# Layer norm ahead of an attention: batch-norm statistics, one normalising pass, a memset in quarters, values projected between the keys

## The diff under test

Mean and variance come from `bn_stats` and `bn_aggr` on VectorE. ScalarE takes the root with the epsilon as its bias. VectorE inverts it, and subtracts the mean and scales in one `tensor_scalar` per tile. ScalarE neither squares nor scales. GpSimd's memset of `ks` becomes four: one at the start, three after the last normalised chunk. The first low half of the keys is taken between the chunks. TensorE projects the values of chunk j, and ScalarE stores them, two places behind its keys instead of after all keys.

```diff
         @block.gpsimd
         def _(pool):
+            pool.memset(ks[:, 0].bitcast(F32), 1.0).then_inc(g_const, 1)
             pool.memset(vs[:, :, :, GD:VCOL], 1.0).then_inc(g_const, 1)
-            pool.memset(ks[:].bitcast(F32), 1.0).then_inc(g_const, 1)
-            pool.wait_ge(g_const, 2)
+            pool.wait_ge(v_xn, CHUNKS)
+            for g in range(1, HGROUPS):
+                pool.memset(ks[:, g].bitcast(F32), 1.0).then_inc(g_const, 1)
+            pool.wait_ge(g_const, HGROUPS + 1)
...
-            def centered(j):
+            def moment(j):
                 dve.wait_ge(x_in[j], 16)
-                dve.tensor_reduce(mean[:, j], xin[:, j], AX.X, ALU.add).then_inc(v_sum, 1)
-                dve.wait_ge(v_sum, j + 1)
-                dve.tensor_scalar(mean[:, j], mean[:, j], 1.0 / DIM, None, ALU.mult).then_inc(v_mean, 1)
-                dve.wait_ge(v_mean, j + 1)
-                dve.tensor_tensor(xin[:, j], xin[:, j], mean[:, j].unsqueeze(2).broadcast_to(wide),
-                                  ALU.subtract).then_inc(v_xc, 1)
-
-            def variance(j):
-                dve.wait_ge(a_sq, j + 1)
-                dve.tensor_reduce(var[:, j], sq[:, j % 2], AX.X, ALU.add).then_inc(v_var, 1)
-                dve.wait_ge(v_var, j + 1)
-                dve.tensor_scalar(var[:, j], var[:, j], 1.0 / DIM, EPS, ALU.mult, ALU.add).then_inc(v_vareps, 1)
-
-            def inverse(j):
+                for t in range(BUFT):
+                    last = dve.bn_stats(stats[:, j, t], xin[:, j, t])
+                last.then_inc(v_stats, 1)
+                dve.wait_ge(v_stats, j + 1)
+                for t in range(BUFT):
+                    last = dve.bn_aggr(moments[:, j, t], stats[:, j, t])
+                last.then_inc(v_moments, 1)
+
+            def normalized(j):
                 dve.wait_ge(a_std, j + 1)
                 dve.reciprocal(rstd[:, j], std[:, j]).then_inc(v_rstd, 1)
+                dve.wait_ge(v_rstd, j + 1)
+                for t in range(BUFT):
+                    last = dve.tensor_scalar(xin[:, j, t], xin[:, j, t], moments[:, j, t, 0:1], rstd[:, j, t:t + 1],
+                                             ALU.subtract, ALU.mult)
+                last.then_inc(v_xn, 1)
...
-            for i in range(CHUNKS + 1):
-                for stage, j in ((variance, i - 1), (centered, i), (inverse, i - 1)):
-                    if 0 <= j < CHUNKS:
-                        stage(j)
-                if i == CHUNKS - 1:
-                    query_rows()
-            for c in range(TILES // BUFT):
+            def low_halves(c):
...
+            moment(0)
+            normalized(0)
+            moment(1)
+            for j in range(2, CHUNKS):
+                moment(j)
+                normalized(j - 1)
+                if j == 3:
+                    query_rows()
+                if j == 4:
+                    low_halves(0)
+            normalized(CHUNKS - 1)
+            for c in range(1, TILES // BUFT):
+                low_halves(c)
...
             def deviation(j):
-                act.wait_ge(v_vareps, j + 1)
-                act.activation(std[:, j], var[:, j], ACT.Sqrt).then_inc(a_std, 1)
-
-            def normalized(j):
-                act.wait_ge(v_rstd, j + 1)
-                for t in range(BUFT):
-                    last = act.activation(xin[:, j, t], xin[:, j, t], ACT.Copy, scale=rstd[:, j, t:t + 1])
-                last.then_inc(a_xn, 1)
+                act.wait_ge(v_const, 1)
+                act.wait_ge(v_moments, j + 1)
+                act.activation(std[:, j], moments[:, j, :, 1], ACT.Sqrt, bias=epsA[:, 0:1]).then_inc(a_std, 1)
...
+            for i in range(CHUNKS + VLAG):
+                for stage, j in ((deviation, i), (save_turned, i - 1), (high_halves, i - 2), (save_values, i - VLAG)):
+                    if 0 <= j < CHUNKS:
+                        stage(j)
...
+            def values(j):
+                if j == 0:
+                    return
+                if j == CHUNKS - 2:
+                    pe.wait_ge(v_qlo, 2)
+                for t in range(4 * (j - 1), 4 * j):
+                    last = pe.matmul(ps[:, VBANK[t // 4], t % 4 * P:(t % 4 + 1) * P], XT[:, t * P:(t + 1) * P],
+                                     w[:, 1, :], start=True, stop=True)
+                last.then_inc(p_v, 1)
+
+            for i in range(CHUNKS + VLAG):
+                for stage, j in ((turn, i), (project, i - 1), (values, i - VLAG)):
                     if 0 <= j < CHUNKS:
                         stage(j)
-            pe.wait_ge(v_qlo, 2)
-            for t in range(TILES):
...
```

More of the change, by code:

```diff
@@ L201, in stage_a @@
         xin = sb("xin", [P, CHUNKS, BUFT, DIM])
-        sq = sb("sq", [P, 2, BUFT, DIM])
-        mean = sb("mean", [P, CHUNKS, BUFT])
-        var = sb("var", [P, CHUNKS, BUFT])
+        stats = sb("stats", [P, CHUNKS, BUFT, 6])
+        moments = sb("moments", [P, CHUNKS, BUFT, 2])
+        epsA = sb("epsA", [P, 1])
         std = sb("std", [P, CHUNKS, BUFT])
@@ L216, in stage_a @@
         w_in, eye_in, cst_in = (sem(n) for n in ("wA_in", "eye_in", "cst_in"))
-        v_const, v_sum, v_mean, v_xc, a_sq, v_var, v_vareps, a_std, v_rstd, a_xn = (
-            sem(n) for n in ("v_constA", "v_sum", "v_mean", "v_xc", "a_sq", "v_var", "v_vareps", "a_std", "v_rstd", "a_xn"))
+        v_const, v_stats, v_moments, a_std, v_rstd, v_xn = (
+            sem(n) for n in ("v_constA", "v_stats", "v_moments", "a_std", "v_rstd", "v_xn"))
         p_xt, a_xt, p_q, a_qhi, v_qlo, p_k, a_khi, v_klo, p_v, a_v, g_const, a_ident = (
@@ L222, in stage_a @@
         block = ctx.enter_context(nc.Block())
-        OWNBANK, half = 4, DIM // 2
+        OWNBANK, half, VLAG = 4, DIM // 2, 3
         VBANK = (7, 4, 5, 6)
@@ L235, in _ @@
             for part in KEY_PARTS:
-                sp.wait_ge(g_const, 2)
+                sp.wait_ge(g_const, 1)
                 sp.wait_ge(*((a_khi, TILES // BUFT) if part[1] == 0 else (v_klo, TILES // BUFT)))
@@ L248, in _ @@
         def _(dve):
+            dve.memset(epsA[:], EPS).then_inc(v_const, 1)
             dve.memset(XS[half:, 0:1], 0.0).then_inc(v_const, 1)
-            wide = [P, BUFT, DIM]
-            def centered(j):
+            def moment(j):
                 dve.wait_ge(x_in[j], 16)
-                dve.tensor_reduce(mean[:, j], xin[:, j], AX.X, ALU.add).then_inc(v_sum, 1)
-                dve.wait_ge(v_sum, j + 1)
-                dve.tensor_scalar(mean[:, j], mean[:, j], 1.0 / DIM, None, ALU.mult).then_inc(v_mean, 1)
-                dve.wait_ge(v_mean, j + 1)
-                dve.tensor_tensor(xin[:, j], xin[:, j], mean[:, j].unsqueeze(2).broadcast_to(wide),
-                                  ALU.subtract).then_inc(v_xc, 1)
@@ L320, in save_turned @@
                 if j == 0:
-                    act.wait_ge(v_const, 1)
+                    act.wait_ge(v_const, 2)
                     act.activation(XQ[:], ps[:, OWNBANK, BUF - OWN:], ACT.Copy)
@@ L336, in high_halves, with save_values @@
                     act.activation(ksplit[0][:, (j - 1) * BANK:j * BANK], ps[:, j - 1, :], ACT.Copy).then_inc(a_khi, 1)
[L338 to L343, removed]
+            def save_values(j):
+                if j == 0:
+                    return
+                c = j - 1
                 act.wait_ge(p_v, c + 1)
@@ L350, in turn @@
             def turn(j):
-                pe.wait_ge(a_xn, j + 1)
+                pe.wait_ge(v_xn, j + 1)
                 for t in range(BUFT):
@@ L368, in _ @@
             pe.wait_ge(w_in, 64)
-            for i in range(CHUNKS + 1):
-                for stage, j in ((turn, i), (project, i - 1)):
+            def values(j):
+                if j == 0:
+                    return
+                if j == CHUNKS - 2:
[6 more added lines that the diff above has]
+                for stage, j in ((turn, i), (project, i - 1), (values, i - VLAG)):
                     if 0 <= j < CHUNKS:
                         stage(j)
-            pe.wait_ge(v_qlo, 2)
-            for t in range(TILES):
[L375 to L378, removed]
 def exp_users():
```

## The computation

```python
def _layernorm(x, axis=-1, eps=1e-05):
    m = jnp.mean(x, axis=axis, keepdims=True)
    v = jnp.var(x, axis=axis, keepdims=True)
    return (x - m) / jnp.sqrt(v + eps)
...
    x = L0_attn_x                      # 1 x 2048 x 128, float32
    xn = _layernorm(x, axis=-1)
    s = _L0_attn_ref(xn, L0_attn_Wv, L0_attn_Wk, L0_attn_Wq, L0_attn_Wo, L0_attn_bo)
    g = _silu(_L0_ffn_ref(xn, ...))
    x = x + s * g
    return x
...
    # _L0_attn_ref: 16 heads of 8
    values = (x @ Wv).reshape(n, s, h, d)
    keys = (x @ Wk).reshape(n, s, h, d)
    queries = (x @ Wq).reshape(n, s, h, d)
    energy = jnp.einsum('nqhd,nkhd->nqkh', queries, keys)
    attention = jax.nn.softmax(energy / np.sqrt(d).astype(np.float32), axis=2)
```

## The kernel as it stood

| what | value |
|---|---|
| time, median of 3 executions | 529.02 us (528.96 to 529.42) |
| span of the profiled execution, slowest of 8 cores | 528.1 us (cores 525.1 to 528.1) |
| mean granted TensorE clock of the cores | 0.975 to 0.986 of full speed |
| busy: PE, DVE, ACT, POOL | 477.8, 436.0, 438.9, 264.9 us |
| first block, until TensorE's first instruction of the second | 0 to 34.63 us |
| landing of the four chunks of the whole sequence (issued at 1.25 to 3.38 us) | median 7.6 us after issue |
| landing of the first chunk (issued at 0.75 us) | 3.5 us after issue |
| landing of `low_rows`, last of the weights that TensorE waits for (issued at 2.88 us) | 7.0 us after issue |

### Its profile

One profiled execution on the slowest core, in us unless ns is written; L12 is line 12 of the kernel. 1 busy time (PEld: TensorE's weight loads), 2 busy tenths in 40 slices (PEclk: granted clock), 3 DMA queues, 4 the chain that ended last, 5 costly groups with the idle time before them and its releaser, 6 DMA issues. The chain is left out here.

```text
span 528.1 us, 14157 instructions; the slowest of 8 cores (525.1 to 528.1 us)
## 1 busy us (share of the span) xinstructions
PE 477.8 (90%) x5058; PEld 351.7 (67%) x5058; DVE 436.0 (83%) x911; ACT 438.9 (83%) x900; POOL 264.9 (50%) x225
## 2 busy tenths in 40 slices
PE   0688999999979999999989789999999999999983
PEld 0454444455457887888877567777788888888762
DVE  5749589997669899899878788999999999999652
ACT  2752589988788998999979988989999999989763
POOL 5033001113367674668751878547667676747500
PEclk9998589999999999999999999999999999999998
DMA  5059601110033242124441143414225221522210
GB/s 149 1 105 282 249 1 41 42 41 1 2 83 95 75 113 81 51 72 120 116 142 31 40 123 90 162 38 121 69 70 191 81 71 30 149 80 72 54 39 10
DMA packets 24148, 44.65 MB, mean 85 GB/s; under 512 B 4752, under 2 KB 9120, under 8 KB 23696
## 3 DMA queue, kind: packets, MB, share of 16 engines
q1 hardware_dynamic: 22672, 41.89, 27.4%
q0 software_dynamic: 688, 1.41, 1.4%
q10 hardware_dynamic: 720, 0.46, 0.3%
HBM read 19.49 MB, written 0.13 MB: 37 GB/s over the span
## 5 line engine op out<-in xcount | busy, mean ns | idle before, releaser
L955 POOL TENSOR_TENSOR rotn<-rot,rnorm 128x512 f32<-128x512 f32 x82 | 85.0, 1047 | 44.7 <-ACT rnorm L1187 40.9
L523 DVE TENSOR_REDUCE part<-banks 128x2 f32<-128x1024 f32 x64 | 75.4, 1220 | 10.3 <-PE banks L684 9.8
L951 POOL TENSOR_TENSOR rot<-rot 128x512 f32<-128x512 f32 x40 | 51.1, 1279 | 63.3 <-DVE rot L1005 63.2
L629 ACT ACTIVATE prob<-ps_e 128x512 f32<-128x512 f32 x128 | 69.3, 597 | 8.6 <-PE ps_e L725 7.0
L1207 ACT ACTIVATE kT<-turns,halves 128x512 f32<-128x512 f32 x84 | 53.5, 696 | 9.6 <-PE turns L1266 8.5
L1277 PE MATMUL banks<-w_hi,x_hi 128*128 128x512 f32 x120 | 56.4, 470 | 4.2 <-issue 3.5
L1005 DVE TENSOR_TENSOR rot<-banks,tab 128x256 f32<-128x256 f32 x156 | 57.9, 411 | 0.0
L1002 DVE TENSOR_TENSOR rot<-banks,tab 128x512 f32<-128x512 f32 x78 | 53.2, 682 | 4.5 <-POOL tab L938 2.6
L1266 PE MATMUL turns<-ident,rotn 128*128 128x128 f32 x328 | 47.2, 276 | 7.5 <-POOL rotn L955 5.6
L944 POOL TENSOR_TENSOR rot<-rot 128x512 f32<-128x512 f32 x38 | 48.1, 1282 | 4.4 <-DVE rot L1005 4.4
L1277 PE MATMUL banks<-w_hi,x_lo 128*128 128x512 f32 x120 | 47.4, 395 | 0.0
(11 more groups left out here) (174 smaller groups left out, 1133.2 us busy)
## 6 DMA issues: line engine op xcount, KB each, us to landing
big<-big SPq DMA_DIRECT2D x120, 128.0 KB, 2.4
w_raw<-in_lqkv SPq DMA_DIRECT2D x18, 512.0 KB, 3.8
big<-big SPq DMA_DIRECT2D x80, 64.0 KB, 2.0
wo_sb<-in_lwo SPq DMA_DIRECT2D x6, 512.0 KB, 5.3
w_sb<-in_lw SPq DMA_DIRECT2D x6, 384.0 KB, 5.8
ks<-w_hi SPq DMA_DIRECT2D x8, 256.0 KB, 7.3
w_sb<-in_lw SPq DMA_DIRECT2D x6, 192.0 KB, 5.8
xin<-in_x_all SPq DMA_DIRECT2D x4, 256.0 KB, 7.6
```

Source lines behind the costliest of these rows:

```text
L523: dve.tensor_reduce(part[:, n % 2, i // CHUNK, :, i % CHUNK:i % CHUNK + 1], ps_s[:, u % SRING], AX.X, ALU.max).then_inc(v_max, 1)
L629: act.activation(prob[:, u % PSLOTS], ps_e[:, ESLOT["exp", u] % ERING], ACT.Exp, scale=GD ** -0.5).then_inc(a_exp, 1)
L951: pool.tensor_tensor(rot[:, 1, HEADS[h]], rot[:, 1, HEADS[h]], rot2[:, 1, HEADS[h]], ALU.add).then_inc(g_addk[h], 1)
L955: pool.tensor_tensor(rotn[:, part, HEADS[h]], rot[:, part, HEADS[h]], rnorm[:, part, HEADS[h]].unsqueeze(2).broadcast_to([P, PAIRS, HD]), ...
```

## A guess before measuring

The change was taken to act only before the first scores (37.17 us), bounded by the path to the last key subtraction; first scores at 31.5 us, 5.7 us sooner, gave 529.0 - 5.7 = 523.3 us, range 519.8 to 526.5.

## On the chip

Run time went up by 1.3%.

The changed kernel takes 537.19 us (536.55 to 541.11, 4 runs) against 529.22 us in the runs beside it: a ratio of 1.0131, interval 1.0093 to 1.0168. It is slower, by less than 2%; 523.3 us was forecast. The profiled execution took 536.55 us, with spans of 527.2 to 534.0 us. Times are medians of all executions, while ratios and counts of cores are over the comparable ones, without those in which the cores of one die ran over 1% longer at a lower clock (here the one of 541.11 us).

The account below looks back on a forecast made before the run.

Parts of the forecast that it names:

- The values between the keys take their work off the tail: First part, before the first scores: projecting the values between the keys removes their work from the tail; no separate size given.
- TensorE can begin at about 9.9 us, when the weights land: First part: TensorE can't begin before about 9.9 us; then 1.1 us transposes, 1.5 us copies, 3.69 us query projection.
- The divided memset gives back 2.9 us of a blocked VectorE: First chunk: GpSimd's 6.99 us memset blocks VectorE's 3.11 us scaling; a quarter first, some 1.7 us, gives back 2.9 us.
- ScalarE is freed, and VectorE's chunk takes about 2.1 us: Per chunk: ScalarE loses a 0.63 us square and 1.26 us of scalings; VectorE drops about 2.06 us, taking about 2.1 us.
- The sum: First part: last normalised chunk at 22 us, last subtraction 25.9 instead of 31.46, first scores 31.5 us, 5.7 us sooner.
- The strongest way to the other side: After the first scores: half clock from about 50 to 70 us lasts some 7 us longer, about 531 us; slower 0.04.
- the rest should move along unchanged: Everything after the first scores keeps its length, so the kernel gains the full 5.7 us: 529.0 to 523.3 us.

## Review

### Why the prediction was wrong

**The main cause.** The values stored and projected between the keys, in queues that run in order, hold back the keys. In the changed kernel ScalarE's store of the values of chunk 1 stands ahead of its copy of the last turned chunk, and the store of the values of chunk 2 ahead of the last high half of the keys. ScalarE waits for TensorE there, 3.18 and 1.61 us on the slowest core (2.13 and 1.62 us on a core at full clock), while the keys' next step is ready. This interleaving put alone into the kernel before made it slower by a ratio of 1.0155 (1.0091 to 1.0218; 539.58 us) and moved the first scores from 37.2 to 40.8 us; taken out of the changed kernel, with all else left, it gave 529.14 us (ratio to before 0.9988, 0.9956 to 1.0021) and first scores at 34.4 instead of 38.1 us. The Trainium skill, page "TensorE: Matmul & The Clock Gate", section "Architectural detail: the array is 16× 32×32, not 1× 128×128", has the queues of ScalarE and VectorE as strictly first in, first out; the trace agrees, with the copy at 29.74 us that had been ready since 26.57.

**It costs twice: late keys, and the clock.** Against the forecast the first scores are 6.6 us late. Against the kernel before they are only 0.9 us later in the median (38.1 and 37.2), and 2.9 us on the slowest core (40.03 and 37.17). Of the 1.9 us between that core and an ordinary one, 0.9 us are weights that land later and 1.3 us half clock of TensorE within the first block (four transposes took 1.11 us instead of 0.66), less 0.3 us in the DMA of the keys. The rest of the loss is TensorE's clock: the slowest core takes 494.0 us from its first scores to the end, where the slowest before took 490.9 and an ordinary core of the changed kernel takes 489.4. On six of the eight cores the ten idle matmuls at the head of the second block fall into half clock, and take 3.94 us instead of 2.57 on one of them. Over all comparable executions the median core went from 525.7 us to 528.9, and the slowest from 527.5 to 534.4.

What sets the slowest apart is half clock (1.2 GHz) that lasts about 24 us after the first scores, and not about 10. Long half clock isn't new: the slowest core of the kernel before had 20.5 us of it, but from 12 us after its first scores, and took 490.9 us from them to the end. In the changed kernel it begins 1.6 us after them, and more cores have a low clock: a mean of 0.971 or less on 9 of 24 cores, against 8 of 200 before, and under 0.970 on the same 9, against none. This goes with the interleaving: 10 of 24 cores are under 0.970 with it alone in the kernel before, 1 of 64 with the values last. Three executions of each kernel with the interleaving are few, and how the interleaving brings it isn't shown. Ahead of the fall at 41.6 us on the slowest core TensorE stood idle 1.21 us for the turned chunk, 2.28 us at the border of the blocks and 1.00 us for the keys' DMA; between 30 and 41 us it was busy for 7.33 of 11 us. Which of these pauses brings the fall isn't settled: with the last one filled by idle matmuls no core of the profiled execution fell before 49.9 us, but one then had half clock for 20.5 us, and the kernel still took 536.07 us. That TensorE starts unevenly over the cores isn't the cause, as with the interleaving alone it starts at 13.95 us on all of them.

Point by point:

- *The values between the keys take their work off the tail.* This is the step that failed. I left the way from the last normalised chunk to the last low half at 3.9 us (3.98 before), and so put the wait for the values at nothing; it was 7.55 us on a core at full clock, 3.6 us more. With the values last it was 3.9 us on the cores at full clock.
- *TensorE can begin at about 9.9 us, when the weights land.* Mis-sized: that was the landing on one core, the earliest of the eight; already in the kernel before the others had it 7.1 to 9.7 us after its issue at 2.88 us. In the changed kernel it is 10.1 to 12.6 us over the cores, 11.6 in the median, and the last normalised chunk came at 24.3 us instead of 22. Before, the landing was hidden behind a start at 13.95 us. With a semaphore of its own for the last small transfer, and the values last, the first scores came 1.3 us sooner (33.1 and 34.4 us, one execution).
- *The divided memset gives back 2.9 us of a blocked VectorE.* The mechanism is right, the gain isn't. With one memset again the four scalings of the first chunk took 2.76 us instead of 1.12, but TensorE waited for the weights anyhow, and the first scores stayed (34.6 and 34.4 us). The Trainium skill, page "SBUF — State Buffer", section "Who interferes with whom", calls the port pair that VectorE shares with GpSimd an exclusive lock, which `tensor_scalar` can take in a two-port mode, and lets a VectorE instruction with at most one input in SBUF and outside these modes go on. The trace fits both: 2.76 us instead of 1.12 for the scalings, and 0.87 us for four statistics beside the memset, as without it.
- *ScalarE is freed, and VectorE's chunk takes about 2.1 us.* Half right, the second size is 0.4 us too small: statistics 0.86, aggregation 0.38, inverse 0.18 and scaling 1.11 us make 2.53 us, no less than VectorE's 2.57 before (0.68, 0.17, 0.69, 0.69, 0.17, 0.17). The gain is ScalarE's 1.9 us per chunk. Together with TensorE's earlier start, and with the values last, this moves the first scores from 37.2 to 34.4 us, and the median span by -2.1 us in the profiled executions (-1.1 us over all).
- *The sum.* Forecast for the first scores: 31.5 us; measured 38.1. On a core at full clock the 6.6 us are 2.5 up to the last normalised chunk (24.48 us), 3.6 in the chain behind it, and 0.5 in the DMA of the keys (6.07 us after the last subtraction ended, where I had 5.6).
- *The strongest way to the other side* was a half clock that lasts some 7 us longer when the load starts sooner, at 531 us. The half clock did last longer on two cores, 24 us against 20.5 on the core that I had read and about 10 on ordinary ones, but the load started later, not sooner, and I had given it 0.04. With it the step "the rest should move along unchanged" failed too: from the first scores to the end the slowest core took 494.0 us instead of 490.9.

### What to carry to other kernels

Work that is put "between" two steps of a chain isn't free because its engine has idle time: the engines here took their work in the order of their queues, so look at what stands behind every inserted wait, and walk the last chunk through the queues step by step. Work whose result is needed only later belongs behind the last step of the critical chain on every engine that it touches. A transfer that was hidden sets the pace once what hid it is shortened: read its landing on all cores, not on one, and where the slowest of eight cores counts, look at the spread of the clock as well as at the median.

### What the runs showed of the hardware that wasn't expected

- The landing of one and the same small transfer, issued at 2.88 us, spreads over the cores from 10.1 to 12.6 us in one execution of the changed kernel (9.9 to 12.6 us in one of the kernel before).
- Four `bn_stats` of 128x128 took 0.87 us and four `bn_aggr` 0.38 us, with or without a GpSimd memset beside them.
- The half clock that follows the start of the scores differs widely between the cores of one execution: 34.0 us on one core of the kernel with the interleaving alone (44 to 78 us, TensorE busy for 33.23 of them), against 6.8 to 10.3 us on most cores of every kernel here. The core with 34.0 us needed 538.3 - 41.05 = 497.3 us from its first scores to the end, where an ordinary core needed 489.4.
- A longer pause of TensorE didn't always bring half clock where a shorter one was followed by it. In the first block of the changed kernel the slowest core stood idle for 2.10 us ahead of the transposes at 23.63 us and fell to half clock before those at 25.46; core 7 stood idle for 3.33 us ahead of the same transposes and kept full clock until 32 us (1.00 from 20 to 32 us).
